# A graph-convolution and expert-FFN kernel: prologue in pairs of tiles, statistics of x first, masks and flag behind the degrees' sums, six copies and a clear on ScalarE

**Profiler page.** One profiled execution on the slowest core, in us unless ns is written; L12 is line 12 of the kernel. 1 busy time (PEld: TensorE's weight loads), 2 busy tenths in 40 slices (PEclk: granted clock), 3 DMA queues, 4 the chain that ended last, 5 costly groups with the idle time before them and its releaser, 6 DMA issues.

```text
span 1168.7 us, 15827 instructions
## 1 busy us (share of the span) xinstructions
PE 997.9 (85%) x5203; PEld 809.9 (69%) x5203; DVE 818.8 (70%) x2026; ACT 502.4 (43%) x920; POOL 628.0 (54%) x651
## 2 busy tenths in 40 slices
PE   1384477989999988883978999999999999999898
PEld 0373354656665765663767888888888888888797
DVE  7855469687869657545676888588788877866754
ACT  0424435243434111112356355454555555557665
POOL 2702577777777777735753676376657656400000
PEclk9987689999999998897989999899999999999999
DMA  5201945444434454524323233332423322110000
GB/s 157 72 20 65 317 142 158 129 125 121 133 111 131 137 169 139 154 76 133 103 81 90 78 95 87 106 92 76 145 64 91 105 91 85 55 45 1 19 1 14
DMA packets 69407, 117.16 MB, mean 100 GB/s; under 512 B 11407, under 2 KB 50790, under 8 KB 69326
## 3 DMA queue, kind: packets, MB, share of 16 engines
q0 software_dynamic: 27552, 75.27, 22.2%
q1 hardware_dynamic: 41774, 40.87, 11.0%
HBM read 99.79 MB, written 16.31 MB: 99 GB/s over the span
## 4 chain that ended last, share of the span: by engine, by line
PE 55%; DVE 20%; issue 6%; ACT 6%; POOL 6%; DMA 5%; DVEq 0%; SPq 0%; ACTq 0%; POOLq 0%
PE psH L1017 18%; PE psE L902 13%; PE psY L1017 8%; POOL ring L607 5%; DMA ring<-table,srcs 4%; PE psH L924 4%; PE psY L924 3%; DVE onehot L1380 3%; ACT hid L760 3%; PE psH L830 2%; PE psY L929 2%; DVE hid_lo L1599 2%; PE psN L968 2%; DVE acc L1663 2%; DVE stats L1445 1%
## 5 line engine op out<-in xcount | busy, mean ns | idle before, releaser
L607 POOL DMA_INDIRECT ring<-table,srcs x574 | 589.5, 1027 | 312.2 <-issue 154.7
L902 PE MATMUL psE<-ring,onehot 128*128 128x256 f32 x1148 | 308.5, 400 | 67.7 <-DMA ring<-table,srcs 60.9
L902 PEld LDWEIGHTS psE<-ring,onehot 128*128 128x128 f32 x1148 | 215.0, 197 | 141.8 <-issue 96.9
L760 ACT ACTIVATE hid<-psH,hid_b,hid_s 128x512 f32<-128x512 f32 (+2 forms) x224 | 163.0, 728 | 191.6 <-PE psH L1017 172.3
L1599 DVE TENSOR_TENSOR hid_lo<-hid,hid_hi 128x512 fp32r<-128x512 f32 (+2 forms) x224 | 140.1, 633 | 146.9 <-ACT hid_hi L763 146.6
L1380 DVE TENSOR_SCALAR onehot<-iota,dm,ew 128x128 f32<-128x128 f32 x574 | 158.4, 360 | 0.3 <-DVE agg L1348 0.3
L763 ACT ACTIVATE hid_hi<-hid 128x512 fp32r<-128x512 f32 (+2 forms) x224 | 131.2, 586 | 7.1
L1017 PE MATMUL psY<-w_hi,hid_hi 128*128 128x256 f32 x400 | 121.1, 303 | 12.6 <-DVE hid_lo L1599 12.6
L1017 PE MATMUL psY<-w_hi,hid_lo 128*128 128x256 f32 x400 | 114.4, 286 | 0.0
L1017 PE MATMUL psY<-w_lo,hid_hi 128*128 128x256 f32 x400 | 114.4, 286 | 0.0
L1436 DVE SCALAR_TENSOR_TENSOR agg<-psE,mask_lo,agg 128x256 f32 x82 | 39.4, 481 | 98.0 <-PE psE L902 96.3
(11 more groups left out here) (252 smaller groups left out, 1437.5 us busy)
## 6 DMA issues: line engine op xcount, KB each, us to landing
ring<-table,srcs POOLq DMA_INDIRECT x574, 2.8
acc<-in_L_ffn_W SPq DMA_DIRECT2D x16, 256.0 KB, 4.2
hn<-in_x SPq DMA_DIRECT2D x6, 512.0 KB, 8.5
normed<-hn SPq DMA_DIRECT2D x6, 512.0 KB, 2.9
table<-agg SPq DMA_DIRECT2D x6, 512.0 KB, 5.3
h_res<-resid SPq DMA_DIRECT2D x5, 512.0 KB, 4.8
h_res<-normed SPq DMA_DIRECT2D x4, 512.0 KB, 5.3
mid<-table SPq DMA_DIRECT2D x1, 2048.0 KB, 13.2
```

The source lines that it names most:

```text
L607: p.indirect_dma_start(ring[:, m % RING, :], None, table[layer], bass.IndirectOffsetOnAxis(ap=srcs[:, col:col + 1], axis=0)).then_inc(s_ga ...
L760: a.activation(hid[:, m, 0:w], psH[:, m, 0:w], ACT.Relu, bias=hid_b[:, l, col:col + 1], scale=hid_s[:, l, col:col + 1]).then_inc(s_hid_fre ...
L902: q.matmul(psE[:, m % 2, 0:D], onehot[:, mc % RING, :], ring[:, mc % RING, :], start=c == 0, stop=c == C - 1).then_inc(s_used, 1)
```

**Starting point.**

| | us |
|---|---|
| median of 3 runs | 1165.99 (1163.36 to 1169.51) |
| the profiled execution, its own time | 1170.58 |
| its span in the profile | 1168.7 |
| TensorE matmul busy | 997.9 (85%) |
| VectorE busy | 818.8 (70%) |
| ScalarE busy | 502.4 (43%) |
| GpSimd busy | 628.0 (54%) |
| mean granted TensorE clock | 0.946 of full speed |

**Reference program.**

```python
# x: 3125 x 256, 50,000 edges (src, dst, edge_weight), sorted by dst
h = layernorm(x);  ew = max(abs(edge_weight), 1e-6)
deg = segment_sum(ew, dst) + 1;  dis = 1 / sqrt(deg)
for W, b, g, be in layer1, layer2:
    xw = h @ W
    agg = segment_sum(dis[src] * ew * dis[dst] * xw[src], dst) + dis**2 * xw + b
    h = h + relu(layernorm(agg, g, be))
x = x + h
# then 8 experts: x + sum_e softmax(mean(n) @ Wr + br)_e * FFN_e(n),  n = layernorm(x)
```

**Modification.**

- Products of the prologue go in 13 pairs of tiles (`XP`), not in blocks of four. Each pair has its own half of `psN`, `psH` and `hT`. TensorE transposes pair p before it multiplies pair p-1, and ScalarE normalises p, evicts the columns of p-1 and the rows of p-2.
- VectorE takes the statistics of x right after it has made the edge weights. The work on destinations, sources, weights, minima and maxima of the groups is moved behind them and between the one-hots. The masks and the flag are computed behind the reduction of the degrees' sums (`deg1`).
- Six copies and an absolute value go from VectorE to ScalarE, whose square-root table is loaded at the start.
- The clear of `dense_A`, one GpSimd memset, becomes five ScalarE copies with scale 0.
- The first weight is loaded behind the second block of x and the list of sources behind the fourth.
- TensorE runs degree batches 0 and 1 between the pairs, and batches 2 and 3 behind all of them. The second and third scaling of the rows waits for the last pair.

```diff
+XP = [(s, min(2, NT - s)) for s in range(0, NT, 2)]
...
+        load_rows(ldst, dst, s_dst_in)
+        load_rows(lew, edge_weight, s_ew_in)
         for b, (s, n) in enumerate(XB[:-1]):
             sp.dma_start(hn[:, s:s + n, :], rows(x, s, n)).then_inc(s_x_in[b], 16)
+            if b == 1:
+                sp.dma_start(gW_sb[:, :, :], gW[0].rearrange("(k p) n -> p k n", p=128)).then_inc(s_gw_in, 16)
+            if b == 3:
+                load_rows(lsrc, src, s_src_in)
         sp.wait_ge(s_pad, 4)
         sp.dma_start(hn[0:LAST, NT - 1, :], x[N - LAST:N, :]).then_inc(s_x_in[-1], 16)
-        sp.dma_start(gW_sb[:, :, :], gW[0].rearrange("(k p) n -> p k n", p=128)).then_inc(s_gw_in, 16)
...
-        pool.wait_ge(s_hn_out, 16 * len(XB))
-        pool.wait_ge(s_xT, len(XB))
-        p.memset(dense_A[:, :, :], 0.0).then_inc(s_A_clear, 1)
...
-        def x_norm(b):
-            s, n = XB[b]
-            act.wait_ge(s_rstd_x, 1 if b < 4 else 2)
-            act.wait_ge(s_x_clean, b + 1)
+        def x_norm(p):
+            s, n = XP[p]
+            act.wait_ge(s_rstd_x, 1 if s < first_half else 2)
+            act.wait_ge(s_x_clean, s // BT + 1)
             for t in range(s, s + n):
                 a.activation(hn[:, t, :], hn[:, t, :], ACT.Identity, bias=nmr[:, t:t + 1],
                              scale=rstd[:, t:t + 1]).then_inc(s_hn, 1)
 
+        def x_columns(p):
+            o, n = p % 2 * 2 * T, XP[p][1]
+            act.wait_ge(s_xT, p + 1)
+            a.activation(hT[:, :, o:o + n * T], psN[:, p % 2, 0:HALF * n * T].rearrange("p (f t) -> p f t", f=HALF),
+                         ACT.Copy).then_inc(s_xT_sb, 1)
+        def x_rows(p):
+            s, n = XP[p]
+            act.wait_ge(s_t1, s + n)
+            a.activation(agg[:, s * D:(s + n) * D], psH[:, p % 2, 0:n * D], ACT.Copy).then_inc(s_t1_raw, 1)
+        a.activation(bnmr[:, 0:1], eps[:, 0:1], ACT.Sqrt).then_inc(s_table, 1)
+        act.wait_ge(s_ew_in, 32)
+        a.activation(lew[:, ROW:2 * ROW], lew[:, 0:ROW], ACT.Abs).then_inc(s_abs, 1)
+        a.activation(iota[:, :], iota_i[:, :], ACT.Copy).then_inc(s_early_act, 1)
+        a.activation(iota_b[:, :], iota_i[:, 0:16], ACT.Copy).then_inc(s_early_act, 1)
+        a.activation(iota_p[:, :], iota_pi[:, :], ACT.Copy).then_inc(s_early_act, 1)
+        act.wait_ge(s_cols, 1)
+        a.activation(in_groups(dcol), by_column(psE[:, 0, :]), ACT.Copy).then_inc(s_early_act, 1)
+        act.wait_ge(s_cols, 2)
+        a.activation(in_groups(ew), by_column(psE[:, 1, :]), ACT.Copy).then_inc(s_early_act, 1)
+        a.activation(ew3[:, :, 0].rearrange("p (g c) -> p g c", c=C), by_column(psE[:, 1, :]), ACT.Copy).then_inc(s_early_act, 1)
         x_root(0, 0, first_half)
-        for b in range(4):
-            x_norm(b)
-        x_root(1, first_half, NT)
-        for b, (s, n) in enumerate(XB):
-            if b >= 4:
-                x_norm(b)
-            act.wait_ge(s_xT, b + 1)
-            a.activation(hT[:, :, 0:n * T], psN[:, :, 0:n * T], ACT.Copy).then_inc(s_xT_sb, 1)
-            act.wait_ge(s_t1, s + n)
-            a.activation(agg[:, s * D:(s + n) * D], psH_f[:, 0:n * D], ACT.Copy).then_inc(s_t1_raw, 1)
+        for p in range(len(XP) + 2):
+            if p < len(XP):
+                if XP[p][0] == first_half:
+                    x_root(1, first_half, NT)
+                x_norm(p)
+            if 0 <= p - 1 < len(XP):
+                x_columns(p - 1)
+            if p >= 2:
+                x_rows(p - 2)
+        act.wait_ge(s_hn_out, 16 * len(XB))
+        for s in range(0, NT, 5):
+            a.activation(dense_A[:, s:s + 5, :], dense_A[:, s:s + 5, :], ACT.Copy, scale=0.0).then_inc(s_A_clear, 1)
...
+        def sources():
+            pe.wait_ge(s_rows, 3)
+            for c in range(C):
+                last = q.transpose(psY[:, 0, c * G:(c + 1) * G], lsrc[:, ROW + c * 128:ROW + (c + 1) * 128], ident[0:G, 0:G])
+            last.then_inc(s_cols, 1)
+        def spans():
+            pe.wait_ge(s_rows, 4)
+            q.matmul(psY[:, 1, 0:2 * G], ones_m[:, :], diag[:, :], start=True, stop=True).then_inc(s_cols, 1)
+        def x_transposes(p):
+            s, n = XP[p]
             pe.wait_ge(s_hn, s + n)
+            if p >= 2:
+                pe.wait_ge(s_xT_sb, p - 1)
             for f in range(HALF):
                 for t in range(n):
-                    last = q.transpose(psN[:, f, t * T:(t + 1) * T], hn[:, s + t, f * 128:(f + 1) * 128], ident[:, :])
+                    last = q.transpose(psN[:, p % 2, (f * n + t) * T:(f * n + t + 1) * T],
+                                       hn[:, s + t, f * 128:(f + 1) * 128], ident[:, :])
             last.then_inc(s_xT, 1)
+        def x_times_w(p):
+            s, n = XP[p]
             pe.wait_ge(s_gw_in, 16)
-            pe.wait_ge(s_xT_sb, b + 1)
-            if b == 0:
-                pe.wait_ge(s_ewc, 1)
-            else:
-                pe.wait_ge(s_t1_raw, b)
+            pe.wait_ge(s_xT_sb, p + 1)
+            if p >= 2:
+                pe.wait_ge(s_t1_raw, p - 1)
             for t in range(n):
                 for f in range(HALF):
-                    last = q.matmul(psH_f[:, t * D:(t + 1) * D], hT[:, f, t * T:(t + 1) * T], gW_sb[:, f, :],
-                                    start=f == 0, stop=f == HALF - 1)
+                    last = q.matmul(psH[:, p % 2, t * D:(t + 1) * D], hT[:, f, (p % 2 * 2 + t) * T:(p % 2 * 2 + t + 1) * T],
+                                    gW_sb[:, f, :], start=f == 0, stop=f == HALF - 1)
                 last.then_inc(s_t1, 1)
+        def x_pairs(first, end):
+            for p in range(first, end):
+                x_transposes(p)
+                if p > 0:
+                    x_times_w(p - 1)
...
-        x_block(0)
-        x_block(1)
+        x_pairs(0, 6)
+        sources()
+        x_pairs(6, 8)
         degrees(0)
-        x_block(2)
+        x_pairs(8, 10)
         degrees(1)
-        x_block(3)
+        x_pairs(10, len(XP))
+        x_times_w(len(XP) - 1)
+        spans()
         degrees(2)
-        x_block(4)
         degrees(3)
-        x_block(5)
         pe.wait_ge(s_deg1_sb, 1)
         for j in range(8):
             last = q.matmul(psY[:, 1, 320:320 + G], shift16[:, 112 - 16 * j:240 - 16 * j], deg1[:, :, j],
                             start=j == 0, stop=j == 7)
         last.then_inc(s_deg, 1)
-        x_block(6)
...
-        pre(v.tensor_reduce(gext[:, 0:1], dstf, AX.X, ALU.min))
-        inside = ldst[:, 2 * ROW:3 * ROW]
-        pre(v.scalar_tensor_tensor(inside, dstf, NOWHERE - 1, dstf, ALU.is_lt, ALU.mult))
-        pre(v.tensor_reduce(gext[:, 1:2], inside, AX.X, ALU.max))
-        dve.wait_ge(s_pool, 3)
-        for i in range(2):
-            pre(v.tensor_scalar(diag[:, i * G:(i + 1) * G], ident[0:G, 0:G], gext[:, i:i + 1], None, ALU.mult))
-        dve.sem_inc(s_rows, 1)
-        dve.wait_ge(s_ew_in, 32)
+        dve.wait_ge(s_abs, 1)
         ewf = lew[:, ROW:2 * ROW]
-        pre(v.scalar_tensor_tensor(ewf, lew[:, 0:ROW], -1.0, lew[:, 0:ROW], ALU.mult, ALU.max))
         pre(v.scalar_tensor_tensor(ewf, ewf, FINITE_MAX, ewf, ALU.is_le, ALU.mult))
         pre(v.tensor_scalar(ewf, ewf, EDGE_MIN, None, ALU.max))
...
+        def destinations():
+            dve.wait_ge(s_early_act, 4)
+            pre(v.tensor_scalar(dint[:, :], dcol[:, :], 15, None, ALU.bitwise_and))
+            pre(v.tensor_copy(bcol[:, :], dint[:, :]))
+            pre(v.tensor_scalar(dint[:, :], dcol[:, :], 4, 7, ALU.arith_shift_right, ALU.bitwise_and))
+            pre(v.tensor_copy(acol[:, :], dint[:, :]))
+        def weights():
+            dve.wait_ge(s_early_act, 6)
+            pre(v.tensor_tensor(rest[:, :], ew[:, :], ew3[:, :, 0], ALU.subtract))
+            pre(v.tensor_copy(ew3[:, :, 1], rest[:, :]))
+            pre(v.tensor_tensor(ew3[:, :, 2], rest[:, :], ew3[:, :, 1], ALU.subtract))
+        def sources():
+            dve.wait_ge(s_src_in, 32)
+            pre(v.tensor_copy(lsrc[:, ROW:2 * ROW], lsrc[:, 0:ROW].bitcast(I32)))
+            dve.sem_inc(s_rows, 1)
+        def spans():
+            pre(v.tensor_reduce(gext[:, 0:1], dstf, AX.X, ALU.min))
+            inside = ldst[:, 2 * ROW:3 * ROW]
+            pre(v.scalar_tensor_tensor(inside, dstf, NOWHERE - 1, dstf, ALU.is_lt, ALU.mult))
+            pre(v.tensor_reduce(gext[:, 1:2], inside, AX.X, ALU.max))
+            dve.wait_ge(s_pool, 3)
+            for i in range(2):
+                pre(v.tensor_scalar(diag[:, i * G:(i + 1) * G], ident[0:G, 0:G], gext[:, i:i + 1], None, ALU.mult))
+            dve.sem_inc(s_rows, 1)
+        def tiles_and_sources():
+            pre(v.tensor_scalar(dint[:, :], dcol[:, :], 127, None, ALU.bitwise_and))
+            pre(v.tensor_copy(dm[:, :], dint[:, :]))
+            pre(v.tensor_scalar(dint[:, :], dcol[:, :], 7, None, ALU.arith_shift_right))
+            pre(v.tensor_copy(tilef[:, :], dint[:, :]))
+            dve.wait_ge(s_cols, 3)
```

(65 more changed lines are left out.)

**After the run.** Faster: a run takes 1.6% less time than it did.

| | before | after | ratio (95% interval) |
|---|---|---|---|
| median, us | 1167.06 (4 runs) | 1147.12 (1146.34 to 1150.90, 4 runs) | 0.9838 (0.9803 to 0.9873) |
| the same, measured again later, us | 1169.68 (13 runs) | 1147.06 (1144.25 to 1148.20, 4 runs) | 0.9792 (0.9757 to 0.9826) |
| profiled execution, span | 1168.7 | 1149.0 | |
| mean granted TensorE clock | 0.946 | 0.948 | |

The kernel became 1.6% to 2.1% faster. The forecast was 1143 us, in a range of 1135 to 1153.

A forecast was written before the change was run, and what follows sets the result against it. The prediction took the serial chain ahead of the first gather, up to the table's last store, as the bound. It summed 15 us to the reduction and 8 us behind it to 23 us, forecasting 1143 us, range 1135 to 1153.

The forecast's parts named there:

- The statistics of x first: Start of the prologue: VectorE reaches the statistics of x at 13 us instead of 24.20, 11 us earlier; normalisation at about 25.
- The products: Prologue matmuls and transposes in pairs: TensorE needs about 46 us, 25 to 71; reduction ends near 78, 15 us earlier.
- the handshakes: Waits between engines over the product pairs: 3 us set aside within TensorE's about 46 us.
- Behind the reduction: Between the degrees' reduction and dis: added masks and flag against removed product block and shorter newton, net 8 to 9 us more gained.
- The newton step: Correction of dis, the reciprocal root of the degrees: 4.88 us beside GpSimd's memset should become 0.2 us.
- The last product block: Between the reduction and dis: this block, 9 us on TensorE, is gone from there.
- the masks and the flag: VectorE work now standing between the reduction and dis: costs about 5 us.
- What follows waits for that table: From the first gather on: everything waits for the table, so its 23 us earlier arrival was counted in full.
- the head: The prologue ahead of the first gather: forecast 23 us shorter, gathers from about 101 us.
- The way to the other side: Product pairs: handshakes do not overlap, nearly 6 us each, 77 us for 13, 1183 us; given little weight.

**Why the prediction was right, and which of its terms were not.**

The main cause: what follows waits for the table of scaled products, and the change shortens the prologue ahead of it. The first gather starts at 98.6 us and not at 125.0, 26.4 us earlier, of which 19.9 us (1167.06 to 1147.12) arrived in the median, and 22.6 us when both were measured again. Of the parts that were undone alone, the staggered pairs carry it: with the stagger undone the kernel took 1188.2 us, 41 us more than after and 1.6% more than before, while with the edge lists put first again it took 1148.2 us and with the clear back on GpSimd 1147.3 us. Pairs in themselves bring nothing; without the stagger the kernel is slower than with the blocks of four, in spite of all the other changes. The copies given to ScalarE, the later masks and the new order of the loads were not undone alone, so their shares aren't known.

- The statistics of x first, "11 us earlier". The start of the normalisation moved even further, from 36.0 to 22.8 us. But as a term of the sum it was mis-sized. With the edge lists done first again, the statistics came 11.0 us later and the first gather only 3.7 us. VectorE's work was not removed, only moved behind, where its last one-hots, done at 66.6 us, and 4.9 us of mask work behind them, up to 71.4 us, set the end of the degrees.
- The products, "46 us, from 25 to 71, the reduction near 78". TensorE needed 36 us, from 24.0 to 60.3, with the first two degree batches: 10 us less than forecast. The prediction summed matmuls of 456 ns from the trace before, which hold stretches at the lower clock: sixteen of them took 3.69 us at a granted clock of 1.00, but 5.78 and 5.35 us where it was 0.50 for the greater part. After, only the first eight were slow, and the mean was 400 ns (25.3 us for 29.3). Nor did the handshakes show, for which 3 us were set aside. But the forecast let TensorE set the end, and it was VectorE that did: TensorE waited 1.9 us for it ahead of the last degree batch, was done with it at 69.3 us, and the reduction began at 71.4 and ended at 73.0 us, 19.9 us earlier and not 15. This is the term of the sum that was furthest off, by 4.9 us.
- Behind the reduction, "net 8 to 9 us more". From its end to `dis` it took 18.2 us before and 11.6 after, 6.6 us less. The newton step went from 4.88 to 0.19 us as forecast. The last product block and the degree matmuls behind it had held VectorE up for 8.3 us there, where 9 were counted, and the masks and the flag cost 6.5 us (73.0 to 79.5) and not 5, 1.7 us of them VectorE's idle time behind the masks, where it loads the flag into a register. The newton step would have escaped GpSimd's memset even without the move of the clear to ScalarE: with the clear back on GpSimd the memset ran at 64.5 us, 22 us ahead of newton, and stretched a cast from 0.19 to 2.64 us instead, which put the first gather 2.3 us later.
- "What follows waits for that table, so I count what it comes earlier." In the two traces of before and after, of the 26.4 us of lead 18.0 were left at the end of the first layer and 19.7 at the end. This assumption of one for one hid the underestimate of the head: 23 us were forecast and 19.9 to 22.6 measured. That the total came out so near is in part luck, since two errors of opposite sign nearly cancelled. In one place of the trace a gather of 0.95 us lasts 3.85 us, up to the end of an unbroken run of VectorE's one-hots, and the gathers' busy time in the first layer (292 to 306 us) goes roughly with the length of the layer (400 to 410 us); that the one causes the other was not shown. When both kernels got a small VectorE reduction ahead of each wide one-hot, 24.4 us of lead at the first gather gave 24.5 us in the medians. How much of the loss is chance and how much belongs to the new prologue stays open.
- The way to the other side, "nearly 6 us each, 77 us, 1183 us", was a sound one. Without the stagger a pair took 6.75 us, with its product at the lower clock, the first gather came 11.8 us later than before, and the kernel took 1188.2 us. With the stagger it did not come about, because the order of both engines keeps one pair ahead: TensorE was busy 36.2 of the 36.3 us of the pairs.

**What to carry to other kernels.**

When two engines hand a tile back and forth, let each work on a different tile, and price the serial form twice: once for the exposed steps and once for the clock that the pauses of TensorE cost. Before counting an earlier start as a gain, add up the work of every engine up to the common end; moving work behind helps only as far as that engine isn't the one that sets this end. Take durations for a denser stage from stretches at the clock that the denser stage will have.

**What the runs showed of the hardware.**

- The pauses of TensorE cost more than themselves. In the serial form it was idle in a third of each of two stretches (busy 13.20 and 13.44 of 20 us) and the granted clock there was 0.83 and 0.66, so 100 matmuls cost 38.0 us. In the staggered form they cost 25.3 us, all but the first eight at 1.00.
- Ahead of the first clock record of a trace (29.1 us in the kernel after, 52.9 us before) the profile shows 1.00, but the first product matmuls took as long as at the lower level: eight took 3.59 us and not 1.89 in the kernel after, sixteen 6.00 us and not 3.69 before.
- One GpSimd memset of 5.43 us holds up a single small VectorE operation: 4.88 us for a `tensor_scalar` on 128x25 before, 2.64 us for a cast on 128x56 when it was moved. A `tensor_tensor` of 2.61 us beside the same memset kept its length. In the other direction a gather lasted 3.85 us, up to the end of an unbroken run of `tensor_scalar`; at the same place, with reductions of 0.17 us between them, the next gathers took 0.98 and 1.12 us. Over the layer 119 such reductions made VectorE busy for 20 us more, about as many gathers over 1.5 us remained (13, where 19 and 14 were), and the kernel didn't gain.
